# Running two experts, instead of one, before the routing of a mixture-of-experts layer is known

### What does this kernel compute?

```python
probs = softmax(xf @ gate_w.T)
top_p, top_i = top_k(probs, 2)
w = top_p / (sum(top_p) + 1e-9)
rank = cumsum(one_hot(top_i), axis=0) - 1          # position among the tokens of that expert
my_rank = sum(rank * oh, axis=-1)
comb = einsum('tk,tke->te', w * (my_rank < capacity), oh)
for e in range(8):
    y = (silu(xf @ gate_proj_w[e].T) * (xf @ up_proj_w[e].T)) @ down_proj_w[e].T
    out = out + comb[:, e:e + 1] * y
```

### Which lines change?

Experts 0 and 1 both run ahead of the weighting; ACT keeps the second one's raw output in a new tile, `second_raw`. The rank matmuls move one chunk later in layer 0 and three in layer 3 (RANKS_AT), the routing rows later in all three (ROWS_AT, by chunk of the two kept experts). SP asks for the copies of experts 2 and 3 once POOL has summed the two weighted tiles; POOL also takes over the bias sum of layer 0 from DVE. The core of the diff:

```diff
-    turns = (n_experts - 2) // 2
+    SHADOW = 2
+    turns = (n_experts - SHADOW - 1) // 2
+    RANKS_AT, ROWS_AT = {"norm": (1, (4, 5)), "open": (None, (4, 5)), "each": (3, (6, 7))}[kind]
...
+         g.sb("second_raw", [P, B, T], F32) as second, \
...
-                more = not isinstance(e, int) or e + 2 < n_experts
-                if more:
-                    sp.wait_ge(s["w_split"].sem, s["w_split"].at(e + 1))
-                    load_weights(e + 2, q)
-                sp.wait_ge(s["added"].sem, s["added"].at(B * (e - 1)))
-                load_comb(e + 1, 1 - q)
-                if more and b1_name:
+                sp.wait_ge(s["w_split"].sem, s["w_split"].at(e + 1))
+                load_weights(e + 2, q)
+                if b1_name:
                     sp.wait_ge(s["full"].sem, s["full"].at(B * FT * (e + 1)))
                     load_bias(e + 2, q)
-
-            for e in range(2):
+                if isinstance(e, int) and e < SHADOW:
+                    return
+                sp.wait_ge(s["added"].sem, s["added"].at(B * (e - SHADOW + 1)))
+                load_comb(e + 2, q)
+
+            for e in range(SHADOW):
                 load_weights(e, e)
                 load_bias(e, e)
-            sp.wait_ge(s["w_split"].sem, s["w_split"].at(1))
-            load_weights(2, 0)
+            for e in range(SHADOW):
+                step(e, e)
             router.store(sp)
             load_comb(0, 0)
             load_comb(1, 1)
-            if b1_name:
-                sp.wait_ge(s["full"].sem, s["full"].at(B * FT))
-                load_bias(2, 0)
             sp.wait_ge(s["first"].sem, s["first"].at(B))
-            loads = (n_experts - 3) // 2
+            load_comb(2, 0)
+            load_comb(3, 1)
+            loads = (n_experts - SHADOW - 2) // 2
             with sp.Fori(0, loads) as i:
-                step(i * 2 + 1, 1)
                 step(i * 2 + 2, 0)
-            for e in range(2 * loads + 1, n_experts - 1):
+                step(i * 2 + 3, 1)
...
             up((0, 0, 0, 0))
-            for c in range(B):
-                up(following(0, 0, 0, c))
-                if c == 0:
+            for m in range(SHADOW * B):
+                e, c = divmod(m, B)
+                up(following(e, e, 0, c))
+                if m == RANKS_AT:
                     router.tensor_ranks(pe)
-                pe.wait_ge(s["lo0"].sem, s["lo0"].at((c + 1) * FT))
-                pe.wait_ge(s["raw0"].sem, s["raw0"].at(c - 1))
-                down(0, c)
-                if c in (1, 2):
-                    router.tensor_rows(pe, c - 1)
+                pe.wait_ge(s["lo0"].sem, s["lo0"].at((m + 1) * FT))
+                pe.wait_ge(s["raw0"].sem, s["raw0"].at(m - 1))
+                down(e, c)
+                if m in ROWS_AT:
+                    router.tensor_rows(pe, ROWS_AT.index(m))
...
-            def keep(c):
-
-                act.wait_ge(s["down"].sem, s["down"].at(c + 1))
-                nc.scalar.activation(acc[:, c], dn_ps[:, c % 2], ACT.Copy).then_inc(s["raw0"].sem, 1)
-
-            if b1_name:
-                act.wait_ge(s["bias0"].sem, s["bias0"].at(16))
-            for c in range(B):
-                chunk(0, 0, c, s["lo0"], 0)
-                if c == 1:
+            def keep(m):
+                e, c = divmod(m, B)
+                act.wait_ge(s["down"].sem, s["down"].at(m + 1))
+                nc.scalar.activation((acc, second)[e][:, c], dn_ps[:, c % 2], ACT.Copy).then_inc(s["raw0"].sem, 1)
+
+            for m in range(SHADOW * B):
+                e, c = divmod(m, B)
+                if b1_name and c == 0:
+                    act.wait_ge(s[f"bias{e}"].sem, s[f"bias{e}"].at(16))
+                chunk(e, e, c, s["lo0"], 0)
+                if m - 1 == RANKS_AT:
                     router.scalar_totals(act)
-                if c:
-                    keep(c - 1)
-                if c >= 2:
-                    router.scalar_rows(act, c - 2)
-            keep(B - 1)
+                if m:
+                    keep(m - 1)
+                if m - 1 in ROWS_AT:
+                    router.scalar_rows(act, ROWS_AT.index(m - 1))
+            keep(SHADOW * B - 1)
+            if SHADOW * B - 1 in ROWS_AT:
+                router.scalar_rows(act, 1)
...
+            reached = 0 if RANKS_AT is None else (RANKS_AT + 2) * FT
 
             def between():
+
                 nonlocal products
-                if gated and products < B * FT:
-                    gate_product(products, products, s["lo0"], 0)
+                if gated and products < (reached or (ROWS_AT[0] + 2) * FT):
+                    gate_product(products, products % (B * FT), s["lo0"], 0)
                     products += 1
 
             def before_ranks():
-
-                while gated and products < 2 * FT:
+                nonlocal reached
+                while gated and products < reached:
                     between()
...
+                reached = 0
 
             router.vector(dve, between, before_ranks)
-            while gated and products < B * FT:
+            reached = SHADOW * B * FT
+            while gated and products < (B + 1) * FT:
+                between()
+            split_weights(2, 0, 1)
+            while gated and products < reached:
...
+            dve.wait_ge(s["lo0"].sem, s["lo0"].at(SHADOW * B * FT))
+            hidden((2, 0, 1, 0))
+
+            for e, kept in enumerate((acc, second)):
+                dve.wait_ge(s[f"comb{e}"].sem, s[f"comb{e}"].at(16))
+                for c in range(B):
+                    dve.wait_ge(s["raw0"].sem, s["raw0"].at(e * B + c + 1))
+                    nc.vector.tensor_tensor(kept[:, c], kept[:, c], cb[:, e, cols(c)], ALU.mult
+                                            ).then_inc(s["weighted0"].sem, 1)
             experts(dve, step)
...
-            for c in range(B):
+            for m in range(SHADOW * B):
+                c = m % B
                 for t in range(FT):
-                    pool.wait_ge(s["hi"].sem, s["hi"].at(c * FT + t + 1))
+                    pool.wait_ge(s["hi"].sem, s["hi"].at(m * FT + t + 1))
                     nc.gpsimd.tensor_tensor(hid[:, c % 2, 1, t], full[:, (c * FT + t) % 4],
                                             f32(hid[:, c % 2, 0, t]), ALU.subtract).then_inc(s["lo0"].sem, 1)
+            for c in range(B):
+                pool.wait_ge(s["weighted0"].sem, s["weighted0"].at(B + c + 1))
+                if b2_name:
+                    pool.wait_ge(s["bias_out"].sem, s["bias_out"].at(c + 1))
+                    nc.gpsimd.tensor_tensor(acc[:, c], acc[:, c], bias_sum[:, c], ALU.add).then_inc(s["biased"].sem, 1)
+                    pool.wait_ge(s["biased"].sem, s["biased"].at(c + 1))
+                nc.gpsimd.tensor_tensor(acc[:, c], acc[:, c], second[:, c], ALU.add).then_inc(s["first"].sem, 1)
...
```

More of the change, by code:

```diff
@@ L1054, in experts @@
             with eng.Fori(0, turns) as i:
-                step(i * 2 + 1, 1, i)
                 step(i * 2 + 2, 0, i + 1)
-            for e in range(2 * turns + 1, n_experts):
+                step(i * 2 + 3, 1, i + 1)
+            for e in range(2 * turns + SHADOW, n_experts):
                 step(e, e % 2, e // 2)
@@ L1108, in _ @@
             load_comb(1, 1)
-            if b1_name:
-                sp.wait_ge(s["full"].sem, s["full"].at(B * FT))
-                load_bias(2, 0)
             sp.wait_ge(s["first"].sem, s["first"].at(B))
-            loads = (n_experts - 3) // 2
+            load_comb(2, 0)
+            load_comb(3, 1)
+            loads = (n_experts - SHADOW - 2) // 2
             with sp.Fori(0, loads) as i:
-                step(i * 2 + 1, 1)
                 step(i * 2 + 2, 0)
-            for e in range(2 * loads + 1, n_experts - 1):
+                step(i * 2 + 3, 1)
+            for e in range(2 * loads + SHADOW, n_experts - 2):
                 step(e, e % 2)
@@ L1149, in step @@
                         up(after)
-                    m = (e - 1) * B + c
+                    m = (e - SHADOW) * B + c
                     pe.wait_ge(s["lo"].sem, s["lo"].at((m + 1) * FT))
@@ L1174, in _ @@
                                      ).then_inc(s["mm"].sem, 1)
-            pe.wait_ge(s["raw0"].sem, s["raw0"].at(B))
+            pe.wait_ge(s["raw0"].sem, s["raw0"].at(SHADOW * B))
             experts(pe, step)
@@ L1229, in _ @@
                     nc.scalar.activation(bias_sum[:, c], r_ps[:, c % 2], ACT.Copy).then_inc(s["bias_out"].sem, 1)
-            act.wait_ge(s["lo0"].sem, s["lo0"].at(B * FT))
+            act.wait_ge(s["lo0"].sem, s["lo0"].at(SHADOW * B * FT))
             def step(e, q, i):
@@ L1235, in step @@
                 for c in range(B):
-                    chunk(e, q, c, s["lo"], B * FT)
+                    chunk(e, q, c, s["lo"], SHADOW * B * FT)
             experts(act, step)
@@ L1270, in hidden @@
                     for t in range(FT):
-                        gate_product((e * B + c) * FT + t, c * FT + t, s["lo"], B * FT)
```

(26 more changed lines are left out.)

### Where does the old version spend its time?

How to read it: one execution, slowest core, us unless ns; L and a number is a source line. 1 busy time by engine, 2 the same in 40 slices (tenths; PEclk the granted TensorE clock), 3 DMA queues, 4 the chain that set the end, 5 groups by cost and what they waited for, 6 DMA issues and landing times. The chain is left out here.

```text
span 1981.6 us, 31443 instructions
## 1 busy us (share of the span) xinstructions
PE 1757.4 (89%) x9938; PEld 1003.3 (51%) x9938; DVE 1302.6 (66%) x2237; ACT 1170.8 (59%) x2095; POOL 342.3 (17%) x348
## 2 busy tenths in 40 slices
PE   5699978999599999999899987999999868987997
PEld 3233346787265565565378843333333324744786
DVE  2688834776356565565368868888888734625687
ACT  3377766887255555555555543777777855244554
POOL 1000003222032332332223330000000000000233
PEclk8699988999699999999989986999999988987899
DMA  2511011210100000000032104000000000000221
GB/s 107 162 40 36 18 33 45 96 64 22 46 5 2 4 5 5 5 2 2 1 106 88 72 14 146 19 19 20 17 17 17 10 0 1 1 0 24 104 87 42
DMA packets 43414, 74.42 MB, mean 38 GB/s; under 512 B 9052, under 2 KB 25108, under 8 KB 39700
## 3 DMA queue, kind: packets, MB, share of 16 engines
q1 hardware_dynamic: 43308, 73.06, 11.3%
HBM read 58.13 MB, written 13.85 MB: 36 GB/s over the span
## 5 line engine op out<-in xcount | busy, mean ns | idle before, releaser
L602 ACT ACTIVATE probs<-scoresT 128x512 f32<-128x512 f32 x768 | 416.7, 595 | 164.4 <-PE scoresT L700 157.0
L627 DVE TENSOR_REDUCE neg_max<-scores 128x2 f32<-128x1024 f32 x384 | 459.7, 1223 | 81.6 <-PE scores L688 80.2
L1133 PE MATMUL up_ps<-h_parts,w_up_parts 128*128 128x512 f32 x1200 | 304.1, 404 | 7.2 <-DVE hidden L1264 4.9
L1133 PEld LDWEIGHTS up_ps<-h_parts,w_up_parts 128*128 128x128 f32 x1200 | 232.9, 195 | 62.8 <-DVE hidden L1264 6.7
L700 PE MATMUL scoresT<-q_stack,k_stack 64*128 64x512 f32 x768 | 194.4, 503 | 39.5 <-ACT probs L602 38.6
L1275 DVE TENSOR_TENSOR hidden_parts<-hidden,hidden_parts 128x512 fp32r<-128x512 f32 x232 | 161.9, 717 | 75.9 <-ACT hidden_parts L1190 68.7
L1141 PE MATMUL down_ps<-hidden_parts,w_down_parts 128*128 128x512 f32 x792 | 205.1, 401 | 3.4 <-DVE hidden_parts L1275 3.3
L711 PE MATMUL values<-probs,v_group 128*32 128x512 f32 x1536 | 206.3, 609 | 0.4 <-ACT probs L602 0.4
L700 PEld LDWEIGHTS scoresT<-q_stack,k_stack 64*128 64x128 f32 x768 | 72.8, 186 | 255.3 <-ACT probs L602 237.0
L688 PE MATMUL scores<-k_stack,q_stack 62*128 62x512 f32 x768 | 167.4, 453 | 34.3 <-DVE neg_max L627 14.3
L1665 DVE CUSTOM_DVE_ANT_0 biased<-scores,alibi 128x128 bf16<-128x128 f32 (+3 forms) x256 | 114.8, 485 | 116.6 <-PE scores L1770 116.6
(11 more groups left out here) (256 smaller groups left out, 2461.9 us busy)
## 6 DMA issues: line engine op xcount, KB each, us to landing
weights_of<-scratch_comb SPq DMA_DIRECT2D x25, 1024.0 KB, 4.7
q_stack<-scratch_q SPq DMA_DIRECT2D x32, 96.0 KB
k_stack<-scratch_k SPq DMA_DIRECT2D x32, 96.0 KB
scratch_q<-hi SPq DMA_DIRECT2D x12, 256.0 KB, 2.8
scratch_k<-hi SPq DMA_DIRECT2D x12, 256.0 KB, 3.3
q_stack<-max_parts SPq DMA_DIRECT2D x192, 4.0 KB
q_stack<-scratch_q SPq DMA_DIRECT2D x64, 48.0 KB
k_stack<-scratch_k SPq DMA_DIRECT2D x64, 48.0 KB
```

What stands on the lines that cost most here:

```text
L602: nc.scalar.activation(probs[:, kt, j], st_ps[:, (TILES * gp + t) % ST_BANKS], ACT.Exp, scale=scale).then_inc(s["exp"].sem, 1)
L627: nc.vector.tensor_reduce(neg_max[:, gp % 2].rearrange("p (h c) -> p h c", h=2)[:, :, u], sc_ps[:, ring_slot(p, name)], X, ALU.max, negate ...
L1133: mm = nc.tensor.matmul(up_ps[:, n % 4], wup[:, q, w_part, k, t * P:(t + 1) * P], hp[:, h_part, cols(c)], start=w_part + h_part == 0, stop ...
```

### How fast was the old version?

| what | value |
|---|---|
| measured time, median of 3 (range) | 1987.11 us (1986.58 to 1989.87) |
| profiled execution, its own time | 1983.38 us |
| its span in the trace | 1981.6 us |
| granted PE clock, mean share of full speed | 0.933 |
| busy share PE / weight load / DVE / ACT / POOL | 89% / 51% / 66% / 59% / 17% |
| PE's first matmul of the three expert stages, at | 285.48, 991.34 and 1814.28 us |

### Faster or slower?

New time over old: 1.0171, so slower.

The changed kernel took 2022.27 us (median of 4, 2018.18 to 2025.32), the kernel before 1987.71 us (median of 4): a ratio of 1.0171, with a 95% interval of 1.015 to 1.0192. It is 34.6 us slower. The profiled execution of the changed kernel took 2025.32 us, with a span of 2023.2 us and a mean granted clock of 0.928 against 0.933.

What follows compares the result with a forecast made beforehand. PE was taken to pace the expert stages. Losses of 32 us against a 14.5 us gain made about 17 us slower, shaded to 15: 2002 us, range 1988 to 2014.

Steps and rivals of the forecast that it cites:

- The mechanism: Hand-over to expert 2: weights requested only after eight DVE multiplies and four POOL adds, then a 4.7 us broadcast; PE starves.
- The gain: Start of the three expert stages: PE's router waits and slow hand-over go, 5.5, 3 and 6 us, together 14.5 us.
- The step that TensorE, no longer waiting for the router, goes straight on to the first down projection: First and third stages: rank matmuls one or three chunks later remove PE's waits of 5.72 and 3.27 us.
- The losses: New hand-over to expert 2: PE starves behind DVE and late weight copies in all three stages, 32 us in all.
- a deduction of 2 us: Whole kernel: about 17 us slower shaded to 15, because tiles already queued absorb some of the stall.
- 9, 7 and 16 us: PE starving: 9 us in the first stage (eight POOL adds), 7 in the middle, 16 in the third (late routing rows).
- 8.2 were forecast: Third stage: 8.2 us from copying the routing rows to the first weighting, formerly hidden, now open.
- the sum on GpSimd (POOL): Ahead of expert 2's weight request: four POOL adds at 1342 ns each, eight adds in the first stage.
- The other side: Hand-over: queued DVE and PE work covers both loads, the 14.5 us stay, 1972.6 us; chance of faster 0.13.

### Why the prediction had the right side but half the size

The forecast was 2002 us, 15 us slower, with a range up to 2014 us; the kernel took 2022.27 us, 34.6 us slower. The main cause is a request that waits for the wrong thing: the broadcast of expert 2's routing weights is asked for only when GpSimd has summed the two kept experts, though the buffer that it fills is free when VectorE has multiplied the first one. VectorE (DVE), which works in order, then stands 15.15 us in layer 0 and 5.14 us in layer 1, and TensorE (PE) behind it. With that request alone moved ahead of the sum, the kernel took 2001.24 us, and its ratio to the kernel before fell from 1.0171 to 1.0077: 18.7 of the 34.6 us. Most of the rest, 12.5 us by the ratios, is the second expert's weighting and adding ahead of expert 2's hidden tiles. With the early request, the rank matmuls and routing rows of layer 3 two chunks earlier and the sums on VectorE the kernel took 1998.55 us (ratio 1.0052); with the second output then neither weighted nor added 1983.42 us (0.9989), no slower than before. No run shows a gain clear of the noise, not even this last one, which leaves out work: what uses up the earlier start of the stages there stays open.

- **The mechanism** was forecast: the first weighted expert is number 2, its weights are asked for behind multiplies and additions, VectorE waits for them and TensorE starves. The trace and the run in which only this request went out earlier show it. What failed is the sum: one step of the gain, and two terms of the loss.
- **The gain, put at 14.5 us (5.5, 3 and 6 us in layers 0, 1 and 3), was about 12 us.** Up to the up matmuls of expert 2's first chunk layer 1 is 40.6 - 37.8 = 2.8 us ahead and layer 3 49.0 - 40.5 = 8.5 us (start of that piece after the stage's first up matmul, before and after). In layer 0 the first down projection started at 302.63 us against 307.90 us before, but the work behind the second one started at 317.69 us against 317.74 us, and 17.7 - 16.9 = 0.8 us of gain is left over the stage. Moved one chunk later, the rank matmuls still waited 2.58 us for ScalarE (ACT), whose copy of the totals stood behind another chunk of hidden tiles, and the down projections on both sides of it took 4.60 us instead of 2.97 us. The step that TensorE, no longer waiting for the router, goes straight on to the first down projection failed in layer 0.
- **The losses, put at 32 us before a deduction of 2 us, were about 50 us, and this is where the size went wrong.** They were priced at 9, 7 and 16 us. Layer 0 took 23.2 us from the last up piece of expert 2 (the twelve up matmuls of its last chunk) to the first of expert 3, where the kernel before takes 5.6 us: 17.7 us. Layers 1 and 3 took 32.4 and 33.4 us from the first up piece of expert 2 to that of expert 3, where four steady chunks are 16.6 us: 15.8 and 16.8 us. Layer 3 came out at its forecast size, in part by luck: from the copy of the routing rows to the first weighting it took 8.0 us (8.2 were forecast), but VectorE's waits for copies there were 3.59, 0.10 and 2.29 us only, and 2.1 us of multiplies slowed beside GpSimd and 2.5 us of matmuls at half clock, both not in the forecast, are in the 16.8 us. In the others two terms were too small. By size they make 5.5 + 2.1 = 7.6 of the 8.7 us that layer 0 was short, and 2.1 + 4.1 = 6.2 of the 8.8 us of layer 1.
- **First, the sum on GpSimd (POOL).** Eight additions at the mean of 1342 ns would be 10.7 us; in layer 0 they took from 365.59 to 381.83 us, 16.2 us. The first one alone took 7.17 us: it ended 1.15 us after VectorE's run of operations did. In layer 1 four additions took 7.47 us instead of 5.4 us. The mean over all such additions did not hold beside a run of VectorE operations.
- **Second, the clock behind each stall.** The idle time was counted, not what follows it. After 15.39 us of idling twelve down matmuls took 5.10 us instead of 2.97 us; in layer 1 two groups of up matmuls took 5.49 and 4.43 us and in layer 3 one took 5.43 us, instead of 2.91 us. These four are 2.1 + 2.6 + 1.5 + 2.5 = 8.7 us more, at a mean granted clock of 0.54, 0.50, 0.65 and 0.52, where 1.00 is full speed. The forecast put them at nothing. It took off 2 us instead for tiles already queued, which absorbed too little: while VectorE was held up, TensorE had one up and one down piece left to run in layers 1 and 3.
- **The other side**, that queued work covers both loads and 1972.6 us come out, is ruled out by the trace: VectorE had nothing left to do for 15.15 us.

What stays open: the profiled executions put 38.3 us into the expert stages, the medians differ by 34.6 us. In two traces of one kernel (the sum on VectorE) whose times differed by 5.6 us, the expert stages made 1.2 us of that, so most of the spread between executions has another source, which was not looked for.

### What carries over to other kernels?

A load should be released by the last reader of its buffer, not by the result that happens to come next; after moving a stage, go through its waits once with that question. When work is moved under a shadow, look at the point where the shadow ends: everything deferred comes due there in one block, in order, ahead of the engine that paces the kernel, here four more multiplies and four more additions in each stage for a shorter wait at its start. Price a stall as its idle time plus the slow group behind it (here 1.5 to 2.6 us each), and an addition on GpSimd by the rows beside a busy VectorE, not by its mean.

### What did the hardware show that was not expected?

One addition of 128x512 on GpSimd, all operands in SBUF, took 7.17 us beside a run of VectorE operations and 1.26 to 1.29 us beside an idle VectorE. It ended 1.15 us after the last of them, so hardly any of its work was done during the run. In layer 1 the first addition took 2.86 us: it ended 1.13 us after VectorE's last multiply of two SBUF tensors, while VectorE went on with two products that read one operand from PSUM. The blocking goes both ways: with both engines at it, two low parts on VectorE took 3.31 us in layer 1 (1.29 us alone), four in layer 0 of the kernel with the early request took 6.54 us (2.49 us alone), and a weight cast of 0.42 us took 1.50 us in layer 1. The Trainium skill, page "SBUF — State Buffer", section "Who interferes with whom", says that a VectorE instruction with two SBUF inputs contends with a GpSimd instruction that reads SBUF, and that of two that contend the one that comes second is blocked outright, for the whole of the other's instruction. The traces agree with the blocking; the 7.17 us lasted over about ten instructions of VectorE, not over one. Removing it by giving the additions to VectorE brought nothing here (1998.55 against 1997.97 us), since VectorE then carried them itself, ahead of the same hidden tiles.
